# A new order of a batch's attention steps on four engines at once

**Profile.** One profiled execution on the slowest core, in us unless ns is written; L12 is line 12 of the kernel. 1 busy time (PEld: TensorE's weight loads), 2 busy tenths in 40 slices (PEclk: granted clock), 3 DMA queues, 4 the chain that ended last, 5 costly groups with the idle time before them and its releaser, 6 DMA issues.

```text
span 2310.8 us, 57931 instructions
## 1 busy us (share of the span) xinstructions
PE 2170.1 (94%) x22549; PEld 1907.2 (83%) x22549; DVE 1358.5 (59%) x3312; ACT 1003.8 (43%) x2149; POOL 1171.7 (51%) x911
## 2 busy tenths in 40 slices
PE   7869999999999997999999999849999999999998
PEld 6759999999999987777777777638999999999997
DVE  7755555555555552578778877645555555555553
ACT  4434434343434342446555555434344444444442
POOL 5755777735354533223344453454777654444443
PEclk9999999999999998999999999869999999999999
DMA  9523444434343424102211121123444443434432
GB/s 365 211 81 68 101 93 99 99 87 98 82 104 81 105 55 119 39 21 76 76 40 59 59 77 75 60 81 94 100 92 102 90 101 86 100 87 99 89 80 32
DMA packets 138440, 211.52 MB, mean 92 GB/s; under 512 B 34092, under 2 KB 114544, under 8 KB 132080
## 3 DMA queue, kind: packets, MB, share of 16 engines
q0 software_dynamic: 57344, 69.21, 17.9%
q1 hardware_dynamic: 80912, 139.72, 17.5%
HBM read 138.13 MB, written 72.88 MB: 91 GB/s over the span
## 4 chain that ended last, share of the span: by engine, by line
PE 52%; DVE 4%; issue 2%; ACT 1%; another core or an unknown queue 0%; POOL 0%; DMA 0%; POOLq 0%; DVEq 0%; ACTq 0%
PE bank L675 16%; PE bank L657 15%; PE bank L768 10%; PE bank L856 3%; PE bank L889 1%; PE bank L824 1%; PE bank L644 1%; PE bank L839 1%; PE bank L874 1%; PE bank L928 1%; PE bank L786 1%; DVE aw L1829 0%; DVE rt L1817 0%; DVE xnl L1803 0%
## 5 line engine op out<-in xcount | busy, mean ns | idle before, releaser
L1167 ACT ACTIVATE h<-bank 128x512 f32<-128x512 f32 x512 | 306.1, 598 | 850.9 <-PE bank L657 740.0
L1738 DVE CAST hh<-h 128x512 fp32r<-128x512 f32 x512 | 241.2, 471 | 692.6 <-ACT h L1167 578.8
L675 PE MATMUL bank<-w2h,hh 128*128 128x256 f32 x2048 | 579.1, 283 | 3.1 <-ACT yb L1185 3.1
L675 PE MATMUL bank<-w2h,hl 128*128 128x256 f32 x2048 | 573.7, 280 | 0.0
L675 PE MATMUL bank<-w2l,hh 128*128 128x256 f32 x2048 | 573.7, 280 | 0.0
L675 PEld LDWEIGHTS bank<-w2h,hh 128*128 128x128 f32 x2048 | 385.1, 188 | 45.4 <-ACT yb L1185 3.6
L675 PEld LDWEIGHTS bank<-w2h,hl 128*128 128x128 f32 x2048 | 384.8, 188 | 41.5
L675 PEld LDWEIGHTS bank<-w2l,hh 128*128 128x128 f32 x2048 | 385.2, 188 | 39.4
L657 PE MATMUL bank<-xh,w1h 128*128 128x512 f32 x1024 | 405.1, 396 | 2.0 <-issue 1.7
L657 PE MATMUL bank<-xh,w1l 128*128 128x512 f32 x1024 | 404.3, 395 | 0.0
L657 PE MATMUL bank<-xl,w1h 128*128 128x512 f32 x1024 | 404.1, 395 | 0.0
(11 more groups left out here) (215 smaller groups left out, 3305.0 us busy)
## 6 DMA issues: line engine op xcount, KB each, us to landing
stg<-in_L_ffn_w SPq DMA_DIRECT2D x64, 1024.0 KB
xb<-acc SPq DMA_DIRECT2D x9, 1024.0 KB
xa<-in_L_attn_x SPq DMA_DIRECT2D x8, 1024.0 KB, 14.4
xn_rows<-xa SPq DMA_DIRECT2D x8, 1024.0 KB
xn_rows<-xn_r SPq DMA_DIRECT2D x8, 1024.0 KB
xr<-acc SPq DMA_DIRECT2D x7, 1024.0 KB
out_rows<-xr SPq DMA_DIRECT2D x7, 1024.0 KB
slot_table<-pay,idx POOLq DMA_INDIRECT x256
```

The lines of the kernel that those rows point to most:

```text
L675: product = pe.matmul(tile_sum(j, t, end), a[:, fj, t * P:(t + 1) * P], c[:, fj, :], start=(fj == 0 and i == 0 and (end or t % 2 == 0)), s ...
L1167: act.activation(h32[fj % 2][:], bank[fj % 2][:], ACT.Gelu_apprx_tanh).then_inc(f.gelu, 1)
L1738: dve.tensor_copy(hh[:, fj, :], h32[fj % 2][:]).then_inc(f.hh, 1)
```

**Starting point.**

| | before |
|---|---|
| median of 3 runs | 2299.08 us (2297.9 to 2301.46) |
| profiled execution, span | 2310.8 us |
| TensorE busy | 2170.1 us, 94% of the span |
| VectorE busy | 1358.5 us, 59% |
| ScalarE busy | 1003.8 us, 43% |
| GpSimd busy | 1171.7 us, 51% |
| mean granted TensorE clock | 0.977 of full speed |

**Computes.**

```python
# x: 8 batches x 1024 tokens x 256 channels, float32
x = x + 0.5 * ffn(layernorm(x))          # mixture of 8 experts, top 2 of a softmax router, capacity 1024 of 8192 tokens
x = x + attention(layernorm(x))
x = x + 0.5 * ffn(layernorm(x))

def attention(x):                        # 16 heads of 16 channels
    q, k, v = split(x @ w_qkv.T); q, k = rope_xpos(q, k)
    y = ((q @ k.T) * 16 ** -0.5 * gamma[h] ** (t - s)  for s <= t, else 0) @ v
    y = (y - mean) / sqrt(var + 1e-5) * gn_weight + gn_bias      # mean, var of a batch and head, over all tokens
    return (silu(x @ w_gated.T) * y) @ w_proj.T
```

**Patch.** The four lists of the attention stage are put in a new order. No step is added, removed or altered, and every step's own waits stay in it (the waits on banks take their numbers from the reordered `BANK_FILLS`). Some steps cross the border between two lists: `scores(n, 0)` and `project(n + 2)` now stand at the end of the list before, `new_state(n, 1)` moves from there into the next list, and the last tile's `output` and `channel_stats` stand in their own batch's list.

```diff
@@ GpSimd, sequence(b) @@
 
                 n = b * NT
                 rotated(n + 2)
+                half_bias(b - 2, 2)
                 head_power(b - 1)
-                half_bias(b - 2, 2)
+                half_bias(b - 2, 3)
                 rotated(n + 3)
-                first_output(b)
-                half_bias(b - 2, 3)
                 rotated(n + 4)
                 slots(b - 3, 1)
+                slots(b - 3, 2)
                 rotated(n + 5)
                 front_power(b + 1)
-                slots(b - 3, 2)
                 rotated(n + 6)
                 slots(b - 3, 3)
                 rotated(n + 7)
                 rotated(n + 8)
                 residual_power(b - 1)
+                first_output(b)
+                half_bias(b - 1, 0)
+                rotated(n + 9)
                 slots(b - 2, 0)
-                rotated(n + 9)
-                half_bias(b - 1, 0)
                 half_bias(b - 1, 1)
 
...
@@ TensorE, sequence(b) @@
             def sequence(b):
 
                 n = b * NT
-                scores(n, 0)
                 project_values(n + 1)
-                project(n + 2)
                 scores(n, 1)
                 turn(n + 1)
+                head_means(b - 1)
+                new_state(n, 1)
+                project(n + 3)
+                residual_pair(b - 2, 2)
+                head_variances(b - 1)
                 memory(n)
+                scores(n + 1, 0)
                 new_state(n + 1, 0)
-                head_means(b - 1)
                 attend(n)
-                residual_pair(b - 2, 2)
-                scores(n + 1, 0)
                 new_state(n + 1, 1)
-                head_variances(b - 1)
                 residual_pair(b - 2, 3)
-                project(n + 3)
                 project_values(n + 2)
+                scores(n + 1, 1)
                 turn(n + 2)
-                scores(n + 1, 1)
                 new_state(n + 2, 0)
                 logits(b - 2)
                 memory(n + 1)
+                new_state(n + 2, 1)
                 logits_back(b - 2)
+                attend(n + 1)
                 scores(n + 2, 0)
+                turn(n + 3)
                 project(n + 4)
-                attend(n + 1)
-                new_state(n + 2, 1)
                 scores(n + 2, 1)
                 project_values(n + 3)
-                turn(n + 3)
                 memory(n + 2)
+                scores(n + 3, 0)
+                new_state(n + 3, 0)
+                attend(n + 2)
+                project(n + 5)
                 counts(b - 2)
-                attend(n + 2)
+                turn(n + 4)
+                scores(n + 3, 1)
                 gate(b, 0)
-                new_state(n + 3, 0)
-                project(n + 5)
-                scores(n + 3, 0)
-                turn(n + 4)
+                gate(b, 1)
+                project_values(n + 4)
                 memory(n + 3)
                 new_state(n + 3, 1)
-                scores(n + 3, 1)
-                project_values(n + 4)
-                gate(b, 1)
-                out_pair(b - 1, 0)
-                scores(n + 4, 0)
                 attend(n + 3)
                 new_state(n + 4, 0)
+                scores(n + 4, 0)
+                project_values(n + 5)
+                project(n + 6)
+                turn(n + 5)
+                out_pair(b - 1, 0)
                 scores(n + 4, 1)
-                project(n + 6)
-                project_values(n + 5)
-                turn(n + 5)
+                memory(n + 4)
                 new_state(n + 4, 1)
+                project(n + 7)
+                front_pair(b + 1, 0)
                 gate(b, 2)
                 new_state(n + 5, 0)
-                project(n + 7)
-                memory(n + 4)
-                front_pair(b + 1, 0)
+                attend(n + 4)
                 new_state(n + 5, 1)
-                attend(n + 4)
                 scores(n + 5, 0)
                 out_pair(b - 1, 1)
                 turn(n + 6)
                 memory(n + 5)
                 scores(n + 5, 1)
+                out_pair(b - 1, 2)
+                gate(b, 3)
                 project_values(n + 6)
-                gate(b, 3)
-                out_pair(b - 1, 2)
+                scores(n + 6, 0)
+                front_pair(b + 1, 1)
+                out_pair(b - 1, 3)
+                scores(n + 6, 1)
+                new_state(n + 6, 0)
                 attend(n + 5)
-                front_pair(b + 1, 1)
+                new_state(n + 6, 1)
+                turn(n + 7)
+                project(n + 8)
                 project_values(n + 7)
-                new_state(n + 6, 0)
-                scores(n + 6, 0)
-                out_pair(b - 1, 3)
-                turn(n + 7)
-                new_state(n + 6, 1)
-                scores(n + 6, 1)
-                project(n + 8)
                 front_pair(b + 1, 2)
                 memory(n + 6)
                 scores(n + 7, 0)
                 new_state(n + 7, 0)
-                project_values(n + 8)
                 attend(n + 6)
                 new_state(n + 7, 1)
+                project_values(n + 8)
                 turn(n + 8)
                 scores(n + 7, 1)
-                new_state(n + 8, 0)
                 project(n + 9)
                 front_pair(b + 1, 3)
                 memory(n + 7)
+                new_state(n + 8, 0)
                 attend(n + 7)
+                scores(n + 8, 0)
                 residual_pair(b - 1, 0)
-                new_state(n + 8, 1)
+                project(n + 10)
                 residual_pair(b - 1, 1)
 
...
@@ ScalarE, sequence(b), cut @@
             def sequence(b):
 
                 n = b * NT
-                output(n - 1)
                 values(n + 1)
                 residual_norm(b - 2, 2)
...
                 output(n)
                 residual_evac(b - 2, 3)
                 values(n + 2)
+                head_norm(b - 1, 0)
+                logits_copy(b - 2)
                 queries(n + 2)
-                logits_copy(b - 2)
-                head_norm(b - 1, 0)
                 head_norm(b - 1, 1)
+                queries(n + 3)
                 output(n + 1)
+                choice_exponents(b - 2)
                 values(n + 3)
-                queries(n + 3)
                 gated_high(b - 1, 0)
+                queries(n + 4)
                 output(n + 2)
+                gate(b, 0)
...
-                if b == B - 1:
-                    output(n + 7)
+                output(n + 7)
...
@@ VectorE, sequence(b), cut @@
 
                 n = b * NT
                 mask(n, 0)
-                channel_stats(n - 1)
-                front_stats(b + 1, 0)
                 channels(b - 1)
+                rotate(n + 2)
+                about_head(b - 1)
                 mask(n, 1)
-                rotate(n + 2)
+                carry(n, 1)
+                rotate(n + 3)
+                head_variance(b - 1)
                 carry(n + 1, 0)
-                about_head(b - 1)
-                front_stats(b + 1, 1)
-                head_variance(b - 1)
                 mask(n + 1, 0)
                 carry(n + 1, 1)
-                front_stats(b + 1, 2)
-                rotate(n + 3)
+                affine(b - 1)
+                front_stats(b + 1, 0)
+                front_stats(b + 1, 1)
                 mask(n + 1, 1)
                 carry(n + 2, 0)
-                channel_stats(n)
-                affine(b - 1)
+                front_stats(b + 1, 2)
+                gating(b - 1, 0)
+                residual_choices(b - 2)
+                carry(n + 2, 1)
+                choice_part(b - 2, 0)
+                mask(n + 2, 0)
+                choice_part(b - 2, 1)
+                mask(n + 2, 1)
+                rotate(n + 4)
+                carry(n + 3, 0)
+                places(b - 2, 0)
+                mask(n + 3, 0)
+                gating(b - 1, 1)
+                places(b - 2, 1)
+                rotate(n + 5)
+                mask(n + 3, 1)
+                gated_low(b - 1, 0)
                 front_stats(b + 1, 3)
-                residual_choices(b - 2)
-                mask(n + 2, 0)
-                choice_part(b - 2, 0)
-                choice_part(b - 2, 1)
-                places(b - 2, 0)
-                gating(b - 1, 0)
-                mask(n + 2, 1)
-                carry(n + 2, 1)
-                places(b - 2, 1)
-                rotate(n + 4)
-                gating(b - 1, 1)
-                carry(n + 3, 0)
-                gated_low(b - 1, 0)
-                mask(n + 3, 0)
+                carry(n + 3, 1)
                 gated_low(b - 1, 1)
...
```

More of the change, by code:

```diff
@@ L1375, in sequence @@
                 values(n + 2)
+                head_norm(b - 1, 0)
+                logits_copy(b - 2)
                 queries(n + 2)
-                logits_copy(b - 2)
-                head_norm(b - 1, 0)
                 head_norm(b - 1, 1)
+                queries(n + 3)
                 output(n + 1)
```

(76 more changed lines are left out.)

**Forecast.** TensorE was taken to set the pace, busy 67.17 of 70.99 us per batch. Nine groups fewer per batch gave about 25 us, less than half expected: likeliest gain 11 us, so 2288 us, between 2272 and 2304.

**Effect.** About level: a run takes 0.48% more time than it did.

The new order is slower. Its median of 5 runs is 2306.33 us (2305.28 to 2311.74), that of the old order on the same chip 2297.90 us (2293.55 to 2301.46): +8.4 us, ratio 1.0048 with a 95% interval of 1.0036 to 1.0061. The profiled execution of the old order, with its span of 2310.8 us, was longer than any of its timed runs, so the two profiles can't simply be subtracted; they show where the time lies, and the timed medians say how much it is.

A forecast was written before the change was run, and what follows sets the result against it.

The forecast's parts named there:

- TensorE sets the pace: In one attention batch of 70.99 us TensorE is busy 67.17 us, against 57.42 us for VectorE.
- no work is removed: The new order of TensorE's attention steps removes no work; what is left is how its steps follow each other.
- there is little to gain from waits for data: TensorE's matmuls wait little for other engines in a batch: the two longest waits are 1.0 us each.
- Nine groups of 128-row steps fewer per batch: TensorE's attention list: 28 separate groups become 19, saving 3.1 us per batch, about 25 us for eight batches.
- I expect less than half of that: Of the 25 us, 11 us likeliest: VectorE works in order, its masks and states asked for at shorter distance.
- the price of a change of shape: TensorE's gap of 0.17 us where the array changes between steps on 32 or 64 rows and on 128.
- The rival, slower at 2315 us: Attention chains wait for VectorE, two more 1.0 us waits per batch beyond group savings, 16 us; slower by over 0.2%: 0.18.
- 0.18 for slower: Chance that the whole kernel gets slower by over 0.2%; faster by over 0.2% had 0.68, within 0.2% 0.14.
- 1.0 us for a wait: Length of the two longest TensorE matmul waits in a batch, used to price the rival's added waits for VectorE.

**Why the prediction was wrong.**

The prediction was 2288 us, a gain of 11 us; the kernel became 8.4 us slower, 2306.33 against 2297.90 us. The main cause: TensorE runs out of instructions. Its code comes in packets of 16,384 bytes, one per 256 instructions or some 125 matmuls, and the new order has 32 holes of over 0.6 us, 44.9 us in sum, in the middle of steps and each at the border of such a block, where the old one has 8 with 9.6 us. With half of `attend`'s matmuls left out in both orders, which thins the instructions and leaves every step and wait, the new order has 11 holes and is 6.0 us faster than the old one, 2271.62 against 2277.60 us.

- **TensorE sets the pace; no work is removed, and there is little to gain from waits for data.** TensorE does set the pace. But there was more to gain from waits than was said: matmul waits on VectorE and ScalarE between 935 and 1465 us fell from over 15 us to under 4 us, about as much as the whole gain that was forecast.
- **Nine groups of 128-row steps fewer per batch, 9 x 2 x 0.17 = 3.1 us, 25 us for eight batches.** Right as far as it goes. Take for each pair of successive steps the shortest usual time from start to start, over the full traces of both orders: the floor so estimated is 65.1 us for a batch of the old order and 61.6 us for one of the new, 3.4 us less, and 505.4 against 480.5 us for all of attention, 24.9 us less. It is an estimate: with the steps told apart in another way it is 29 to 30 us.
- **"I expect less than half of that", for waits on VectorE.** This is the step that failed, and its reason with it. Not half but all of the gain was lost, and more: by the timed medians the new order is 8.4 us behind, and 8.9 us with the code shifted by 16 matmuls. In the profiles the time above that floor grew from 61.6 to 86.6 us in the two profiles, 25.0 us, and from 46.3 to 73.4 us, 27.1 us, in the pair with the code shifted. The reason that was given, VectorE's masks and states asked for at shorter distance, is not what the trace has: the waits of `attend` for the masks fell from 6.1 us to none. The loss was not put down to the right place: the idle time that the waits call "issue" was taken for the price of a change of shape, 0.17 us each, and it was not asked how fast TensorE uses up its code when short matmuls stand together. The pairs of weight load and matmul of `attend` follow each other at some 10 ns, so its 128 instructions, half a block, are through in 0.65 to 0.7 us, against 5.8 us for a block on average. Of the 95 blocks of attention, TensorE went through 18 in under 3.3 us in the new order, and idled for over 0.5 us at the end of every one; in the old order it was 9, and 5 of them ended so. With the code shifted it was 17 against 9.
- **The rival, slower at 2315 us.** The side was right, and the mechanism was not: it named waits for VectorE's masks and states in chains like state, attend, state, scores. It is in just such chains that the holes lie, 16 of the idle times in `attend` alone (19.0 us), but in the middle of the step, where no wait is. With 16 matmuls put in ahead of attention a hole moved from matmul 44 of an `attend` to matmul 29 of it, and kept its number from the start of the program. One wait for VectorE did grow, but not one that the rival named: that of the head variances for the head statistics, from 0.5 to 3.2 us, and to 6.3 us with the code shifted.
- **The range, 2272 to 2304 us, and 0.18 for slower.** Both rested on the two prices that the trace had shown, 0.17 us for a change of shape and 1.0 us for a wait. The price of the code supply was in the trace of the old order as well, as a hole of 2.1 us inside a `new_state` at 1193 us (`1193.14 0.14 PEld L839 LDWEIGHTS bank<-vz,qk 64*32 64x32 f32 x3 [2.01 <-issue]`); one such row in the middle of a step would have been reason for a wider range.

Part of the loss is the clock: within attention the new order spent 30.9 us at half clock against 17.1 us, 17.9 against 9.0 us with the code shifted. At half clock a stretch loses at most half its length, so this is at most 7 us of the first difference. Not all of it comes from holes: 13.7 of the 30.9 us, and 10.2 of the 17.9 us, lie behind the wait for the head statistics of VectorE. No run removed that wait, so how much of the 8.4 us is its doing is not shown; it is there as well with half of `attend` left out, where the new order is the faster one.

Open is why a block comes late at one boundary and in time at another. The holes end 2.2 to 3.0 us after the start of their packet, and the packets take 1.1 us (median), much as in the old order with 1.0 us; but what holds the start of a packet back was not found. A collision with the large loads and stores may have part in it: in the new order 18 of the 30 late packets between 935 and 1470 us overlapped with packets of those (queue 1), but only 9 of the other 63. It is not enough by itself, as in the old order 20 of 89 packets that brought no hole overlapped too; no run moved the loads. That the joining of short steps is what starves the supply rests on the cut of `attend`, on the count of fast blocks and on where the holes lie. Fast blocks are not the whole of it either: 16 blocks of the new order that ended in idle time had taken 3.6 to 6.5 us. An order between the old and the new one was not run. Nor was a kernel run in which all holes are gone, so that the full 25 us of the floor can be had is not shown.

**What to carry to other kernels.**

Straight-line code of very short matmuls has a third limit beside the array and the waits: the supply of instructions, here one block of 256 instructions per packet. Before steps are joined to save the gaps between them, count instructions per microsecond over stretches of a block or two, and look in the trace for idle time in the middle of a step, where no wait stands. An order that is better by its gaps and waits can lose all of it there. Fewer instructions for the same work would then be the thing to try; here only a cut that also left work out was run.

**What the runs showed of the hardware that was not expected.**

- TensorE's code came in packets of 16,384 bytes, 92 in 530 us; holes lay 124 to 125 matmuls or multiples of that apart, and ended 2.2 to 3.0 us after the start of the newest packet (30 of 30 in the new order). All 32 holes of the new order began 77 or 78 instructions past a multiple of 256.
- Holes move with the place of the code: 16 matmuls put in ahead of attention moved them by 15 or 16 matmuls in the list, in both orders, with a median that changed little (2293.02 us in the old order beside 2294.91 us without the shift).
- A single hole of 1.4 us, in a stretch in which TensorE was busy for 2.19 of 3.40 us, was followed by a granted clock of 0.50 for 3.3 us; so was a wait of 1.6 us for VectorE, with 1.84 of 3.40 us busy, for 6.7 us. Most holes of the new order were followed by no fall.
- The times of one kernel spread unevenly: the shifted new order's over 20.5 us (2293.35 to 2313.88, 10 runs), the old order's over 8.6 us (2290.42 to 2299.02, 19 runs); with half of `attend` left out it was 1.1 us in the old order (2276.56 to 2277.64) and 5.2 us in the new one (2268.71 to 2273.94), in 4 runs each.
